# Attention 1 as sixteen pipelined units of one key tile with halving maxima and sums, and FFN 2 with one branch and paired outputs

**Trace summary.** How to read it: one execution, slowest core, us unless ns; L and a number is a source line. 1 busy time by engine, 2 the same in 40 slices (tenths; PEclk the granted TensorE clock), 3 DMA queues, 4 the chain that set the end, 5 groups by cost and what they waited for, 6 DMA issues and landing times.

```text
span 2219.5 us, 30671 instructions
## 1 busy us (share of the span) xinstructions
PE 1703.4 (77%) x10791; PEld 1278.8 (58%) x10792; DVE 1209.5 (54%) x2181; ACT 801.9 (36%) x1752; POOL 242.0 (11%) x234
## 2 busy tenths in 40 slices
PE   5999843966667775358887999899867775599998
PEld 3777642844344553135554677777744444599997
DVE  5555347128998999765664443434466663522221
ACT  2555411215333342225554622212177762122221
POOL 1111002421000000021110000000010000233332
PEclk8999955988778887568998999999989985799999
DMA  7554060244223220655541300000165426422221
GB/s 142 68 68 59 1 251 15 43 90 71 34 41 51 37 29 1 213 102 69 68 59 67 146 2 2 2 2 2 36 93 74 65 29 214 182 41 38 34 36 29
DMA packets 91948, 144.65 MB, mean 65 GB/s; under 512 B 13802, under 2 KB 80882, under 8 KB 88434
## 3 DMA queue, kind: packets, MB, share of 16 engines
q1 hardware_dynamic: 76450, 115.44, 24.0%
q0 software_dynamic: 15360, 27.28, 7.7%
HBM read 75.63 MB, written 27.79 MB: 47 GB/s over the span
## 4 chain that ended last, share of the span: by engine, by line
PE 59%; DVE 23%; issue 7%; ACT 5%; DMA 3%; SPq 2%; DVEq 0%; POOL 0%; ACTq 0%; POOLq 0%
PE ps L1211 11%; PE ps L1286 6%; PE ps L861 6%; PE ps L1297 6%; PE ps L1196 3%; PE ps L915 3%; DVE mx L1817 3%; DVE hpart L1898 3%; PE ps L852 3%; DVE hsum L1903 3%; PE ps L1131 2%; PE ps L1121 2%; PE ps L824 2%; ACT pT L1417 2%; PE ps L774 1%
## 5 line engine op out<-in xcount | busy, mean ns | idle before, releaser
L1817 DVE TENSOR_REDUCE mx<-ps 128x2 f32<-128x512 f32 x256 | 169.8, 687 | 148.8 <-PE ps L827 76.9
L1412 ACT ACTIVATE pT<-ps 128x512 f32<-128x512 f32 x256 | 146.0, 595 | 165.8 <-PE ps L855 91.4
L852 PE MATMUL ps<-Qpack,Kpack 99*128 99x256 bf16 (+1 forms) x768 | 165.9, 289 | 34.7 <-ACT pT L1417 16.6
L824 PE MATMUL ps<-Kpack,Qpack 97*128 97x256 bf16 x512 | 119.0, 293 | 47.5 <-DVE mx L1817 27.5
L861 PE MATMUL ps<-pT,V 128*32 128x256 f32 x1536 | 116.8, 421 | 48.5 <-DVE V L1836 42.0
L1286 PEld LDWEIGHTS ps<-xgT,XNT 128*128 128x128 f32 x1280 | 150.5, 193 | 1.9
L1286 PE MATMUL ps<-xgT,XNT 128*128 128x128 f32 x1280 | 150.6, 276 | 0.0
L1297 PE MATMUL ps<-w,mid 128*128 x640 | 144.6, 379 | 0.0
L1417 ACT ACTIVATE pT<-ps,nmax 128x256 f32<-128x256 f32 x256 | 118.0, 496 | 56.4 <-DVE nmax L1827 55.5
L861 PE MATMUL ps<-probs,V 128*32 128x256 f32 x512 | 68.2, 533 | 83.3 <-DVE probs L1907 83.3
L1211 PE MATMUL ps<-partB,h 128*128 128x512 f32 x512 | 124.9, 406 | 8.9 <-DVE partB L2193 7.6
(11 more groups left out here) (302 smaller groups left out, 3417.6 us busy)
## 6 DMA issues: line engine op xcount, KB each, us to landing
Qpack<-QP SPq DMA_DIRECT2D x192, 128.0 KB, 6.9
w<-in_w SPq DMA_DIRECT2D x16, 1024.0 KB, 6.9
Kpack<-KP POOLq DMA_DIRECT2D x96, 128.0 KB, 4.6
Kpack<-KP SPq DMA_DIRECT2D x96, 128.0 KB, 4.3
ctxT<-in_ctxT SPq DMA_DIRECT2D x32, 256.0 KB, 6.8
h<-h_rows SPq DMA_DIRECT2D x2, 4096.0 KB, 22.5
wd<-in_wd SPq DMA_DIRECT2D x4, 1536.0 KB, 14.8
xn_rows<-xn SPq DMA_DIRECT2D x16, 256.0 KB, 2.9
```

The costliest lines, as they stand in the source:

```text
L824: mm = pe.matmul(A[2 + h % 2][:, t], Qpack[j][0:MASK_ROW + 1, h, t * P:(t + 1) * P], Kpack[j][0:MASK_ROW + 1, h], start=True, stop=L != 0)
L852: mm = pe.matmul(A[h % ring][:, t], Kpack[par][0:rows, h, t * P:(t + 1) * P], Qpack[par][0:rows, h], start=True, stop=L != 0)
L1412: act.activation(pT[h % 8][:], A[h % 2][:], ACT.Exp).then_inc(s["exp_done"], 1)
L1817: dve.tensor_reduce(mx[:, :, h], A[2 + h % 2][:], AX.X, ALU.max).then_inc(s["smax_done"], 1)
```

**Starting point.**

| | us |
|---|---|
| median of 3 runs (lowest, highest) | 2218.71 (2217.88, 2219.03) |
| the profiled execution | 2221.51 |
| its span in the trace | 2219.5 |
| PE busy in the span | 1703.4 (77%) |
| DVE busy | 1209.5 (54%) |
| ACT busy | 801.9 (36%) |
| POOL busy | 242.0 (11%) |

**Computes.**

```python
energy = jnp.einsum('bhqd,bhkd->bhqk', Qh, Kh) * scale
attn = jax.nn.softmax(energy, axis=1)
out = jnp.einsum('bhqk,bhkd->bhqd', attn, Vh)
```

```python
h = jax.nn.silu(_tlin(x, w1_w, w1_s)) * _tlin(x, w2_w, w2_s)
h = jax.nn.gelu(_tlin(h, h1_w, h1_s), approximate=False)
h = jax.nn.gelu(_tlin(h, h2_w, h2_s), approximate=False)
return _tlin(h, w3_w, w3_s)
```

**Patch.** In attention 1 the work is cut into 16 units u, one key tile of one batch each. ScalarE copies all eight score banks of a unit as bf16 into a new SBUF tile `S1` (16 heads), and VectorE halves them: 16 to 8, 4, 2, 1 heads, into one bf16 maximum `m1`, subtracted by a single product. The sums over heads are halved in the same way in f32. Units overlap: score products and copies of unit u+1 are interleaved with those of unit u that feed the exponentials, in one ring of the four banks A counted by `sc1_ps` and `sc1_done`; values follow two units behind, outputs further. `probs` becomes a ring of three units. The loop of slots is written out. Key packs go from SP to GpSimd's queue; query packs stay on SP. The values get their bias in the instruction that lays them out. Tiles move in SBUF (`S1` lies on `xn`, `M8` on `Oq` and what follows, the third packs behind `pT`).

In FFN 2 one If chooses the form for everything after the first hidden layer of chunk 0; in its first branch the three other chunks are written out, in the second they are a loop. The first two output tiles of a hidden layer, and of the last one, are computed side by side over the parts c; hidden tiles use four banks (`HID2`), the last layer one bank a tile (`LAST2`).

```diff
 # TensorE
+        HID2 = (ps[4], ps[5], ps[0], ps[1])
+        LAST2 = (ps[6], ps[7], ps[4], ps[5])
...
+        def copied1(u, k):
+            return k + 1 if u == 0 else HPH + H * (u - 1) + max(k, 2 * k - AHEAD1 + 1) + 1
+        def exped1(u, k):
+            return HPH + H * u + (min(2 * k + AHEAD1, HPH + k) if u + 1 < UNITS1 else k) + 1
...
+                        elif L == 1 and b > 1:
+                            pe.wait_ge(s["q_evac"], 8 * i + b)
+                            pe.wait_ge(s["v_copied"], 8 * i + b - 1)
...
+                def less_maxima(u, k):
+                    b, t = divmod(u, ST)
+                    n_ = exped1(u, k)
                     if k == 0:
+                        pe.wait_ge(s["m1_ready"], u + 1)
+                    pe.wait_ge(s["sc1_done"], n_ - 4)
                     for f in range(2):
+                        pe.matmul(A[(n_ - 1) % 4][:, f], Kpack[b % 2][0:ROWS, 2 * k + f, t * P:(t + 1) * P],
+                                  Qpack[b % 2][0:ROWS, 2 * k + f], start=True, stop=False)
+                        mm = pe.matmul(A[(n_ - 1) % 4][:, f], nident_bf[:], m1[u % 2][:], start=False, stop=True)
+                    mm.then_inc(s["sc1_ps"], 1)
...
+                def unit1(u):
+                    b, even = u // ST, u % ST == 0
+                    nearer, later, back = u + 1 < UNITS1, even and exists(b + 2), (u - 5) // ST
+                    if nearer:
+                        for k in range(AHEAD1):
+                            for_maxima(u + 1, k)
+                    if even and b:
+                        proj_v(b, b % CTX_RING)
+                    for k in range(HPH):
+                        less_maxima(u, k)
+                        if nearer and k + AHEAD1 < HPH:
+                            for_maxima(u + 1, k + AHEAD1)
+                        if k % 2 == 0 and u >= 2:
+                            values1(u - 2, k // 2)
+                        if later and k in (1, 3):
+                            for c in range(KC):
+                                key_product(b + 2, (b + 2) % CTX_RING, (b + 2) // CTX_RING, k // 2, c)
+                        if later and k in (5, 6):
+                            for c in range(KC):
+                                query_product(b + 2, k - 5, c)
+                        if not even and back >= 0 and k < CH:
+                            for half in range(2):
+                                output_product(back, k // 2, 2 * (k % 2) + half)
...
+                    wait(pe, s["f2_act"], gelus - 2)
+                    if stage == 0:
+                        wait(pe, s["f2_y"], ch * TPC)
+                    for c in range(HT):
+                        parts_ready(ch, stage, c)
+                        for o in range(2):
+                            product(o, c)
+                    if stage == 0:
+                        pe.wait_ge(s["f2_hA"], ch * HT + HT)
+                    for o in range(2, HT):
+                        wait(pe, s["f2_act"], gelus + o - 3)
                         for c in range(HT):
+                            product(o, c)
...
+                def rest(x16):
+                    hidden(0, 1, x16)
+                    last(0, x16)
+                    if x16:
+                        for ch in range(1, NCH):
+                            chunk(ch, x16)
+                    else:
+                        with pe.Fori(1, NCH) as ch:
+                            chunk(ch, x16)
...
-                rest(0)
-                with pe.Fori(1, NCH) as ch:
-                    either(wide(1), lambda x16: [up(ch, o, x16) for o in range(HT)])
-                    either(wide(0), lambda x16: hidden(ch, 0, x16))
-                    rest(ch)
+                either(wide(1), rest)
 # ScalarE
+                def copy1(u, k):
+                    n_ = copied1(u, k)
+                    act.wait_ge(s["sc1_ps"], n_)
+                    if k == 0 and u:
+                        act.wait_ge(s["m1_step"], 4 * (u - 1) + 2)
+                    act.activation(S1[:, 2 * k:2 * k + 2], A[(n_ - 1) % 4][:], ACT.Copy).then_inc(s["sc1_done"], 1)
...
+                    for k in range(HPH):
+                        exp1(u, k)
+                        if nearer and k + AHEAD1 < HPH:
+                            copy1(u + 1, k + AHEAD1)
+                        if later and even and k == 4:
+                            split_k(b + 2, b % 2, 0)
...
 # VectorE
+                def pair_maxima1(u, half):
+                    dve.wait_ge(s["sc1_done"], copied1(u, 4 * half + 3))
+                    h = HPH * half
+                    dve.tensor_tensor(M8[:, 4 * half:4 * half + 4], S1[:, h:h + 4], S1[:, h + 4:h + 8], ALU.max).then_inc(s["m1_step"], 1)
+                def maxima1(u):
...
+                    dve.tensor_tensor(M8[:, 0:4], M8[:, 0:4], M8[:, 4:8], ALU.max).then_inc(s["m1_step"], 1)
...
+                    dve.tensor_tensor(M8[:, 0:2], M8[:, 0:2], M8[:, 2:4], ALU.max).then_inc(s["m1_step"], 1)
...
+                    dve.tensor_tensor(m1[u % 2][:], M8[:, 0], M8[:, 1], ALU.max).then_inc(s["m1_ready"], 1)
...
+                def normalise1(u, half):
+                    if half == 0:
+                        dve.wait_ge(s["sum1_step"], 6 * u + 6)
+                    hh = probs[u % PROB_RING][:, HPH * half:HPH * (half + 1)]
+                    dve.tensor_tensor(hh, hh, hsum[:].unsqueeze(1).to_broadcast([P, HPH, S]), ALU.mult).then_inc(s["norm1"], 1)
...
+                def unit1(u):
+                    b, even = u // ST, u % ST == 0
+                    before, nearer, later, back = u > 0, u + 1 < UNITS1, exists(b + 2), (u - 5) // ST
+                    if before:
+                        pair_sums1(u - 1, 1)
+                        sums1(u - 1)
+                    if nearer:
+                        pair_maxima1(u + 1, 0)
+                    if even and b:
+                        take_values(b, b % 2)
+                    if later and not even:
+                        rest_q(b + 2, b % 2)
+                    if before:
+                        normalise1(u - 1, 0)
+                    if later and not even:
+                        low_k(b + 2, b % 2)
+                    if before:
+                        normalise1(u - 1, 1)
+                    if nearer:
+                        pair_maxima1(u + 1, 1)
+                        maxima1(u + 1)
+                    pair_sums1(u, 0)
+                    if later and even:
+                        rest_k(b + 2, b % 2)
+                    if later and not even:
+                        low_q(b + 2, b % 2)
+                    if not even and back >= 0:
+                        if back == 0:
+                            bias_in()
+                        residual(back)
```

More of the change, by code:

```diff
@@ L509, in attention @@
                     slots_keys(slot_keys)
+                elif L == 1:
+                    packs1(0)
+                    for b in range(2, CTX_RING):
+                        load_ctx(b, b)
+                    slots_keys(slot1)
                 else:
@@ L763, in attention @@
                 w_total = 16 * 4 * (i + 1)
-                v_before = 8 * sum(l in (1, 2) for l in n_att[:i])
+                v_before = 8 * sum(l == 2 for l in n_att[:i])
                 def key_product(b, par, v, f, c):
@@ new lines, in values1 @@
+                def values1(u, c):
+                    b, t = divmod(u, ST)
+                    if c % 2 == 0:
+                        pe.wait_ge(s["norm1"], 2 * u + c // 2 + 1)
+                    if t == 0 and c == 0:
+                        pe.wait_ge(s["v_copied"], 8 * i + b + 1)
+                        wait(pe, s["on_ready"], 8 * i + b)
+                    for h in range(GROUP * c, GROUP * (c + 1)):
+                        r0 = VW * (h % GROUP)
+                        mm = pe.matmul(O[c // 2][r0:r0 + VW, c % 2], V[b % 2][:, t, h], probs[u % PROB_RING][:, h],
+                                       start=t == 0 and c % 2 == 0, stop=t == ST - 1 and c % 2 == 1)
+                    mm.then_inc(s["av1_done"], 1)
@@ L1203, in hidden @@
                     w, part = ((h1_2, partA), (h2_2, partB))[stage]
-                    for o in range(HT):
-                        wait(pe, s["f2_act"], (2 * ch + stage) * HT + o - 1)
-                        bank = ps[4 + o % 2][:].rearrange("p a b -> p (a b)")
-                        for c in range(HT):
-                            if o == 0:
-                                parts_ready(ch, stage, c)
-                            for v in range(2):
-                                mm = pe.matmul(bank, as_read(w[:, c, o * P:(o + 1) * P], x16), as_read(part[:, v, c], x16),
-                                               start=v + c == 0, stop=v == 1 and c == HT - 1)
-                        mm.then_inc(s["f2_mm"], 1)
+                    gelus = (2 * ch + stage) * HT
@@ new lines, in product @@
+                    def product(o, c):
+                        bank = HID2[o % 4][:].rearrange("p a b -> p (a b)")
```

(25 more changed lines are left out.)

337 lines of the change are left out of this document (155 added, 182 removed).

**Forecast.** VectorE was taken to bound attention 1, TensorE FFN 2. Profiled 2221.5 − 122 (attention 1) − 24 (FFN 2) = 2075.5, the median 2.8 below: 2073 us; own range 2058 to 2090, overall range 2056 to 2106.

**Outcome.** The kernel now needs 6.7% less time.

The changed kernel takes **2069.83 us** (median of 4 runs, 2067.34 to 2076.27) against 2218.87 beside it: a ratio of 0.9333, 95% interval 0.9312 to 0.9355. The forecast was 2073. The profiled execution took 2070.09 us, its span is 2068.4.

The account below looks back on a forecast made before the run.

Parts of the forecast that it names:

- VectorE's durations: Attention 1: formula 0.159 us plus 1.041 per thousand f32 elements; a unit's sums with reciprocal 6.55, normalising halves 4.58, maxima 2.80.
- The first rival: Attention 1: bf16 maxima pass one element a cycle, not two, 1.99 us × 15 units later: 2103 us; chance 0.10.
- The batch: Attention 1: VectorE needs 32 to 33 us a batch, against 43.48 busy and 48 elapsed.
- The start: Attention 1: first product at about 516 us instead of 519.82, second maxima at 534.
- The end: Attention 1: last normalisation ends at 776, residual 6.7 us later instead of 10.2; the stage ends 122 us earlier.
- No wait of `sc1` products over 2 us: Sign in attention 1: VectorE's list shows no wait over 2 us for score products.
- the last rival: Attention 1: four banks hand over in lock step, 1.65 us a score tile, stage 57 later: 2249 us; chance 0.03.
- second rival: Attention 1: TensorE's clock, held at a mean of 0.6 by pauses, becomes the bound: 2135 us; chance 0.07.
- FFN 2: Term: 10.2 us saved in each of chunks 2 and 3, 5 in chunk 1; 24 taken, between 12 and 26.
- the second one's gap goes: FFN 2: the 2.27 us gap before the second hidden layer and its slower start (31.57 against 30.18) vanish.
- The third rival: FFN 2: gap before the second hidden layer stays, being VectorE's parts; only back edges go: 2085 us; chance 0.07.
- The sum: Whole kernel: 122 us from attention 1 and 24 from FFN 2 off the profiled 2221.5, giving 2075.5; median 2073.

**Why the prediction was right, and where it was not.**

- **VectorE's durations**: right. Sums, reciprocal and halves came within 10 ns of the formula (1.217 for 1.225, 2.283 for 2.291), and the maxima at the fast end (0.66 to 0.69 for 0.69). The first rival's price holds too: with the rate taken away the kernel took 2105.5 for its 2103. The Trainium skill's rule ("VectorE: DVE Perf Modes", Mode 2×_1P), that a two-tensor instruction passes two 16-bit elements a cycle only with step one, holds here, by 660 against 1272 ns.
- **The batch**: 32 to 33 was forecast, for a batch with everything in it, and that takes 31.6; the mean of seven is 30.9, as the first ones have no residual. The whole agrees, from the second maxima to the last normalisation's end 239.9 us for 242.
- **The start**: late by 4.5 at the first product and 3.4 at the second maxima. Counted from the normalisation, the first product was to come after 22.2 us and came after 26.7 (516.65): VectorE's first remainder was 1.2 late, and the query packs landed 9.6 us behind their last issue, not 6.7 as taken from the old start. Key packs go beside them now on GpSimd's queue; whether that is why was not tried. The key remainder did wait beside GpSimd's addition (9.14 us), as taken.
- **The end**: 7.8 from the last normalisation's end to the residual for 6.7. All together 119.5 for 122: right in size, with the late start and end partly made up by the shorter middle.
- **"No wait of `sc1` products over 2 us"**: wrong in the first unit alone (2.6 and 4.6), right behind it. So the banks do not hand over in lock step, as the last rival had it. (Its sum takes the 2.8 us between profile and median off twice: 2221.5 + 57 − 24 − 3 is 2252, not 2249.)
- **TensorE's clock** (second rival): near 0.9 as forecast (0.890 over the whole). In the run with the scores twice the work added there raised the clock (0.96 to 0.99 in one stretch) and the time by no more than the runs differ.
- **FFN 2**: right in its rows (85.3 a chunk, measured 84.8, 84.6 and 84.7), mis-sized in the term (24 for 27.8: I left 2 of my 26 out, chunk 0, which I left as it was, gave 0.7, and the layers run at 29.9 for my 30.0), and wrong in its mechanism. For "the second one's gap goes" the sum has no reason but the pairs, which give VectorE's parts more time; the gap went because no branch stands in a loop any more, and pairs alone are worth about 3 us. The third rival, built on VectorE's parts, was wrong in its other half too, as back edges alone cost nothing. The row itself misled: it names VectorE as what ended the wait, and the same code elsewhere shows it as issue. What the third rival holds against itself, that the first part was ready long before, was the right reading (23 us before). The slower start was the clock at 0.50 behind the pause and went with it, as forecast. That the term came out near was in part luck: its reasons, pairs and back edges, are worth 3 and 1.5 us by themselves.
- **The sum**: 146 forecast, 149.0 between the medians; of the 151.1 between the profiles 3.8 was run to run. Attention 1 gave 2.5 less than its term and FFN 2 3.8 more, so that the whole came within 3 us is also in part luck.

**What to carry to other kernels.**

Where one engine is busy 90% of a stage, sum its durations: work put on it was paid nearly in full (35.7 of 37.4 us), work taken off gave less (some 20 of 27), and work for an engine that still pauses cost next to nothing. An activation moved to a free engine must share the table set of what runs there, and its place in that engine's order decides whether the gain comes. A branch around every step of a hardware loop can cost more than branches and loop alone (25 us for 5.2 and 1.5). Before blaming the engine that a wait names, look when its result was ready; pauses put down to issue, and packets of the instruction queue near them, are a hint at the program's own code, no price.

**What the runs showed of the hardware.**

A bf16 maximum of 1024 elements takes 0.660 us with step one and 1.272 in steps of two, over the 1.217 of an f32 sum of that size. A loop of one path of FFN 2 is fetched once (3 packets of 16 KB against 9 for three straight chunks) and its back edge shows no pause. Behind a pause of 2.27 us TensorE's granted clock was 0.50 for 3 us, and the layer took 1.4 us longer. The logarithm and the exponential load separate table sets, 1.283 us each time, unless the set with both is loaded first. An f32 remainder of two SBUF tiles stood 9.14 us beside GpSimd's addition of 8.82, against 0.68 elsewhere.
